# A third weight buffer ahead of a soft mixture of experts, and the first two groups' first stages in a row

### What does this kernel compute?

```python
# token embedding + layernorm, linear attention (12 heads), residual; then, with D=192, N=64 experts, H=768:
def _L0_ffn_ref(x, phi, scale, w1, b1, w2, b2):
    xn = _l2norm(x, axis=2)
    phin = scale * _l2norm(phi, axis=0)
    logits = jnp.einsum('bmd,dnp->bmnp', xn, phin)
    d = jax.nn.softmax(logits, axis=1)
    c = jax.nn.softmax(logits.reshape(b_, m_, n_ * p_), axis=-1).reshape(b_, m_, n_, p_)
    xs = jnp.einsum('bmd,bmnp->bnpd', xn, d)
    h = jax.nn.gelu(jnp.einsum('bnpd,ndh->bnph', xs, w1) + b1[None, :, None, :], approximate=False)
    ys = jnp.einsum('bnph,nhd->bnpd', h, w2) + b2[None, :, None, :]
    return jnp.einsum('bnpd,bmnp->bmd', ys, c)

h = _L0_tok_ref(...)                              # [16, 128, 192]
h = h + _L0_attn_ref(_layernorm(h), Wq, Wk, Wv, Wo)
h = h + _L0_ffn_ref(_layernorm(h), phi, scale, w1, b1, w2, b2)
```

### What was edited?

- `ahead_next`, a third buffer ahead in `late`, takes the tenth pair's w1; it is loaded behind `ahead_w2`, and VectorE copies it into slot 1's w1 part after group 0's bias.
- TensorE runs the first stages of groups 0 and 1 in a row, group 1's into PSUM banks 5 and 6 in place of 0 and 1. The loads into slots 4 to 7 of w1 therefore stand before those into the w2 slots 1 to 3 in the queue.
- `h_sb`, `h_t` and `act_t` become one buffer, the odd rows of `combine_t`; bias and gelu are done in place, and group 1's copies wait for group 0's second stage. The turned logits go to banks 0 and 1.
- The copy of the ninth pair's w2 into slot 0, and the making of `perm` and `bb_of_row`, move in VectorE's order; the permute of group 0 moves behind group 1's transposes.

```diff
--- before.py
+++ after.py
@@ -29,7 +29,7 @@
 W2C = 2 * KT2 * D
 SLOT = W1C + W2C
 EARLY_SLOT = 6
-LATE = 7560
+LATE = 7300
 TABLES = (8000, 128, 2)
 NB = 4
 FIRST = 3
@@ -70,10 +70,13 @@
             return views, at
 
 
-        (logit, by_expert, wide, y_sb0, y_sb1), end = carve(late, 0, [B * NE, NE * B, 4 * S, D, D])
-        assert end <= W1C + W2C, end
-        (h_sb, h_t, act_t, bb_of_row, perm, b2_rows, expert_rows, max_c, den_c, rec_c), end = carve(
-            late, W1C + W2C, [F, F, F, 4, 2 * P, D, P, B, B, B])
+        (y_in, perm, y_sb0, y_sb1, wide, bb_of_row, max_c, den_c, rec_c), end = carve(
+            late, 0, [2 * D, 2 * P, D, D, 4 * S, 4, B, B, B])
+        assert end <= W1C, end
+        (logit, by_expert), end = carve(late, W1C + W2C, [B * NE, NE * B])
+        assert end <= 2 * W1C + W2C, end
+        (b2_rows, expert_rows, par), end = carve(late, 2 * W1C + W2C, [D, P, 2])
         assert end <= LATE, end
         logit = logit.rearrange("p (b n) -> p b n", b=B)
 
@@ -82,17 +85,17 @@
         wide = wide.rearrange("p (i m) -> p i m", i=4)
         perm = perm.rearrange("p (o r) -> p o r", o=2)
 
-        weight_rows = combine_t[:, 1:B:2, :]
-        h_sb = h_sb.rearrange("p (t c) -> p t c", t=KT2)
-        h_t = h_t.rearrange("p (t e b) -> p t e b", t=KT2, e=G)
-        y_in = act_t[:, 0:2 * D]
-        act_t = act_t.rearrange("p (t r) -> p t r", t=KT2)
+        weight_rows = combine_t[:, 0:B:2, :]
+        h_sb = combine_t[:, 1:2 * KT2:2, :]
+        act_t = h_sb
         y_sb = [y_sb0, y_sb1]
         b2_rows = b2_rows[0:NE, :]
 
         ahead_w1 = late[:, 0:W1C].rearrange("p (k f) -> p k f", k=KT1)
         ahead_w2 = late[:, W1C:W1C + W2C].rearrange("p (e t d) -> p e t d", e=2, t=KT2)
+        ahead_next = late[:, W1C + W2C:2 * W1C + W2C].rearrange("p (k f) -> p k f", k=KT1)
 
         def w1_slot(k):
             return ring[:, k * SLOT:k * SLOT + W1C].rearrange("p (k f) -> p k f", k=KT1)
@@ -116,9 +119,9 @@
         assert end <= W1C, end
         (w_o, w_o_rest, yn, yn_t, xn, xn_t, exp_d, disp, disp_t, phi_a, phi_pad, w_pad), end = carve(
             late, W1C, [J * D, J * D, J * D, 3 * S, J * D, 3 * S, S, S, P, J * P, P, 2 * 2 * DB])
-        (stats, mv, var, rs, tmp, eps, log_v, small, par, den_y, rec_y, phi_w), end = carve(
-            late, end, [36, 12, 8, 8, 8, 6, 8, 16, 2, J * H, J * H, 6])
-        assert end <= LATE, end
+        (stats, mv, var, rs, tmp, eps, log_v, small, den_y, rec_y, phi_w), end = carve(
+            late, end, [36, 12, 8, 8, 8, 6, 8, 16, J * H, J * H, 6])
+        assert end <= 2 * W1C + W2C, end
 
         at = EARLY_SLOT * SLOT + 3 * 8 * S
         one_hot = [ring[:, at:at + J * FIRST * S], late[:, W1C + 2 * J * D:W1C + 2 * J * D + J * FIRST * S]]
@@ -168,6 +171,7 @@
         b2_loaded = sem("b2_loaded")
         ahead_w1_loaded = sem("ahead_w1_loaded")
         ahead_w2_loaded = sem("ahead_w2_loaded")
+        ahead_next_loaded = sem("ahead_next_loaded")
         zeroed = sem("zeroed")
         consts_ready = sem("consts_ready")
         par_ready = sem("par_ready")
@@ -311,6 +315,9 @@
             return (5, 6, 7, 2, 3, 5, 6, 7)[n] if g == NG - 2 else (5, 6, 7, 0, 1, 5, 6, 7)[n]
 
 
+        def h_bank(g, part):
+            return (5 if g == 1 else 0) + part
         def at_end(n, scalar):
             return (n % 4 < 2) == scalar
 
@@ -373,22 +380,39 @@
             sp.wait_ge(xs_full, NC)
             sp.dma_start(ahead_w2, w2_pairs[SLOTS]).then_inc(ahead_w2_loaded, 16)
 
-            for g in range(2, NG):
+            sp.dma_start(ahead_next, w1_pairs[SLOTS + 1]).then_inc(ahead_next_loaded, 16)
+            sp.wait_ge(w1_used, 1)
+            load_w1(2, SLOTS + 2)
+            load_w1(3, SLOTS + 3)
+            sp.wait_ge(w1_used, 2)
+            for slot in range(GP, SLOTS):
+                if slot > GP:
+                    sp.wait_ge(w1_loaded[slot - 3], 32)
+                load_w1(slot, SLOTS + slot)
+            sp.wait_ge(w2_used, 1)
+            for slot in range(1, GP):
+                sp.wait_ge(w1_loaded[slot + 4], 32)
+                load_w2(slot, SLOTS + slot)
+            sp.wait_ge(w2_used, 2)
+            for slot in range(GP, SLOTS):
+                sp.wait_ge(w2_loaded[0][slot - 3], 32)
+                load_w2(slot, SLOTS + slot)
+            for g in range(4, NG):
                 i, u = g // 2, g % 2
                 own = range(GP * u, GP * (u + 1))
                 sp.wait_ge(w1_used, g - 1)
                 for slot in own:
                     if slot >= GP * u + 3:
                         sp.wait_ge(w1_loaded[slot - 3], 16 * (i + 1))
-                    if g == 2 and slot == 0:
-                        continue
                     load_w1(slot, i * SLOTS + slot)
                 sp.wait_ge(w2_used, g - 1)
                 if g < NG - 1:
                     for slot in own:
                         sp.wait_ge(w1_loaded[slot], 16 * (i + 1))
-                        if g == 2 and slot == 0:
-                            continue
                         load_w2(slot, i * SLOTS + slot)
                 else:
                     for half in range(2):
@@ -731,7 +755,7 @@
             def turn_logits():
                 pe.wait_ge(stashed, NC)
                 for c in range(NC):
-                    ins = turn(pe, psum[:, 5 + c // 4, (c % 4) * P:(c % 4 + 1) * P], combine_t[:, J * c, :], P)
+                    ins = turn(pe, psum[:, c // 4, (c % 4) * P:(c % 4 + 1) * P], combine_t[:, J * c, :], P)
                 ins.then_inc(logits_turned, 1)
 
             def turn_combine():
@@ -785,6 +809,25 @@
                     ins = mm(psum[:, 4, e * D:(e + 1) * D], expert_rows[0:NE, :], b2_rows, e == 0, False)
                 ins.then_inc(b2_added, 1)
 
+            def first_stage(g):
+                i, u = g // 2, g % 2
+                pe.wait_ge(group_ready, 2 * (g + 1))
+                if g == 0:
+                    pe.wait_ge(last_placed, 2)
+                if g == SOFT + 1:
+                    pe.wait_ge(log_c_ready, 1)
+                for k in range(GP):
+                    pe.wait_ge(w1_loaded[GP * u + k], 16 * (i + 1))
+                for kt in range(KT1):
+                    for part in range(2):
+                        for k in range(GP):
+                            ins = mm(psum[32 * k:32 * k + 32, h_bank(g, part), 0:F // 2], group_slots[:, u, kt, k, :],
+                                     w1_slot(GP * u + k)[:, kt, part * (F // 2):(part + 1) * (F // 2)],
+                                     kt == 0, kt == KT1 - 1)
+                ins.then_inc(w1_used, 1)
+            first_stage(0)
             for g in range(NG):
                 i, u = g // 2, g % 2
                 if g == NG - 1:
@@ -794,19 +837,12 @@
                 elif g > SOFT + 1:
 
                     pe.wait_ge(added, (g - 2) * NC + 5)
-                pe.wait_ge(group_ready, 2 * (g + 1))
                 if g == 0:
-                    pe.wait_ge(last_placed, 2)
-                for k in range(GP):
-                    pe.wait_ge(w1_loaded[GP * u + k], 16 * (i + 1))
-                for kt in range(KT1):
-                    for part in range(2):
-                        for k in range(GP):
-                            ins = mm(psum[32 * k:32 * k + 32, part, 0:F // 2], group_slots[:, u, kt, k, :],
-                                     w1_slot(GP * u + k)[:, kt, part * (F // 2):(part + 1) * (F // 2)],
-                                     kt == 0, kt == KT1 - 1)
-                ins.then_inc(w1_used, 1)
-                if 0 < g < NG - 1:
+                    first_stage(1)
+                elif g > 1:
+                    first_stage(g)
+                if 1 < g < NG - 1:
                     permute(g - 1)
                 if g == NG - 1:
                     rows_under(g, 0)
@@ -821,6 +857,8 @@
                     ins = turn(pe, psum[:, 2 + t // 4, (t % 4) * P:(t % 4 + 1) * P], h_sb[:, t, :], P)
                     if t in (3, KT2 - 1):
                         ins.then_inc(h_turned, 1)
+                if g == 1:
+                    permute(0)
                 if g == SOFT + 1:
                     turn_combine()
                 if SOFT < g < NG - 1:
@@ -1180,36 +1218,46 @@
                     dve.tensor_tensor(rows, rows, psum[:, sum_bank(g, n), 0:J * D].rearrange("p (j d) -> p j d", j=J),
                                       ALU.add).then_inc(added, 1)
 
-            turned_logits = psum[:, 5:7, :].rearrange("p k (b n) -> p (k b) n", n=NE)
+            turned_logits = psum[:, 0:2, :].rearrange("p k (b n) -> p (k b) n", n=NE)
 
             choose_experts(0)
-            for e in range(2):
-                to = perm[:, e, :].rearrange("p (y v e h j) -> p y h v e j", y=2, v=2, e=G, h=2)
-                of = ident.rearrange("p (e y h v j) -> p y h v e j", e=G, y=2, h=2, v=2)
-                for y in range(2):
-                    for h in range(2):
```

(37 more changed lines are left out.)

### Where does the old version spend its time?

How to read it: one execution, slowest core, us unless ns; L and a number is a source line. 1 busy time by engine, 2 the same in 40 slices (tenths; PEclk the granted TensorE clock), 3 DMA queues, 4 the chain that set the end, 5 groups by cost and what they waited for, 6 DMA issues and landing times.

```text
span 294.5 us, 6342 instructions
## 1 busy us (share of the span) xinstructions
PE 241.9 (82%) x2577; PEld 152.0 (52%) x2577; DVE 167.6 (57%) x495; ACT 102.8 (35%) x255; POOL 62.7 (21%) x78
## 2 busy tenths in 40 slices
PE   1967889999999999998989959688774773789990
PEld 1945566687877878556245434344331331344450
DVE  6786969789897975863345644355440440535302
ACT  1014565757668585723223350020200200200211
POOL 4748785866404000000100000000000000000000
PEclk9999799999999999998699995899996897999997
DMA  4579287674970000099599999999999999999916
GB/s 82 163 174 340 41 297 207 244 253 139 342 300 3 3 1 2 2 382 414 174 350 381 424 423 408 421 419 411 417 422 413 417 420 411 416 422 398 383 39 214
DMA packets 22077, 82.26 MB, mean 279 GB/s; under 512 B 2560, under 2 KB 8416, under 8 KB 17952
## 3 DMA queue, kind: packets, MB, share of 16 engines
q1 hardware_dynamic: 18192, 78.37, 68.0%
q0 software_dynamic: 2208, 2.56, 4.3%
q10 hardware_dynamic: 1648, 0.94, 1.2%
HBM read 80.09 MB, written 1.77 MB: 278 GB/s over the span
## 4 chain that ended last, share of the span: by engine, by line
PE 44%; DMA 33%; DVE 12%; ACT 5%; issue 3%; SPq 1%; DVEq 0%; ACTq 0%
PE psum L493 38%; DMA ring<-in_L_ffn_w_dram 32%; PE psum L272 5%; DVE late L883 2%; DVE ring L878 2%; ACT ring L1304 2%; DVE hidden L1180 1%; DMA ring<-in_mask_BS_i_dram 1%; ACT late L1421 1%; ACT ring L1291 1%; DVE late L910 1%; DVE late L1085 1%; DVE hidden L963 1%; DVE late L956 1%; DVE hidden L888 1%
## 5 line engine op out<-in xcount | busy, mean ns | idle before, releaser
L493 PE MATMUL psum<-late 32*128 32x192 f32 (+5 forms) x608 | 60.7, 326 | 15.1 <-DVE hidden L1180 10.2
L493 PE MATMUL psum<-ring 128*32 128x128 f32 (+5 forms) x908 | 62.1, 322 | 5.7 <-ACT ring L1304 2.4
L493 PEld LDWEIGHTS psum<-late 32*128 32x128 f32 (+3 forms) x608 | 44.1, 188 | 33.6 <-DVE hidden L1180 12.8
L493 PEld LDWEIGHTS psum<-ring 128*32 128x32 f32 (+3 forms) x908 | 42.6, 147 | 18.5 <-issue 6.7
L493 PE MATMUL psum<-ring,group_slots 128*32 128x384 f32 x384 | 38.7, 559 | 11.7 <-DMA ring<-in_L_ffn_w_dram 11.0
L493 PE MATMUL psum<-ring,late 128*32 128x384 f32 (+2 forms) x428 | 45.4, 500 | 1.5 <-ACT late L1427 1.4
L1180 DVE TENSOR_TENSOR hidden<-hidden,psum 128x384 f32<-128x384 f32 x60 | 29.2, 550 | 26.4 <-PE psum L493 26.1
L1199 DVE COPY late<-psum 128x384 f32<-128x384 f32 x8 | 7.9, 983 | 48.6 <-PE psum L493 48.6
L878 DVE SCALAR_TENSOR_TENSOR ring<-ring,late 128x512 f32<-128x512 f32 x48 | 31.7, 701 | 6.8 <-ACT ring L1304 5.7
L487 POOL COPY group_slots<-slots_t 64x192 f32<-64x192 f32 (+1 forms) x16 | 5.5, 346 | 134.0 <-PE psum L493 87.2
L493 PEld LDWEIGHTS psum<-ring,group_slots 128*32 128x32 f32 x384 | 14.3, 124 | 35.1 <-issue 33.5
(11 more groups left out here) (121 smaller groups left out, 224.2 us busy)
## 6 DMA issues: line engine op xcount, KB each, us to landing
ring<-in_L_ffn_w_dram SPq DMA_DIRECT2D x58, 1152.0 KB, 10.8
ring<-in_L_ffn_w_dram SPq DMA_DIRECT2D x8, 576.0 KB, 6.0
late<-in_L_ffn_w_dram SPq DMA_DIRECT2D x2, 1152.0 KB, 9.0
out_dram<-hidden SPq DMA_DIRECT2D x4, 384.0 KB, 3.8
late<-in_L_tok_tok_table_dram,late POOLq DMA_INDIRECT x16, 3.4
ring<-in_L_tok_type_table_dram SPq DMA_DIRECT2D x1, 192.0 KB, 3.1
pos_type_table<-ring SPq DMA_DIRECT2D x1, 192.0 KB, 1.9
ring<-in_L_attn_Wq_dram SPq DMA_DIRECT2D x2, 96.0 KB
```

The lines of the kernel that those rows point to most:

```text
L493: return pe.matmul(to, of, by, start=start, stop=stop, skip_group_check=True)
```

### How long did it take before?

| | before |
|---|---|
| time, median of 3 runs | 297.69 us (294.92 to 298.63) |
| profiled execution: its own time | 296.2 us |
| profiled execution: span | 294.5 us |
| TensorE busy (matmul) | 241.9 us, 82% |
| VectorE busy | 167.6 us, 57% |
| ScalarE busy | 102.8 us, 35% |
| DMA | 82.26 MB, mean 279 GB/s |
| chain that ended last | PE 44%, DMA 33%, VectorE 12%, ScalarE 5% |

### What was predicted before the run?

The prediction took the kernel to be bound by the stream of expert weights, 2.82 us per transfer. From 297.7 us it took 2.8 us for the filled hole and 1.8 us for the denser start: 293.1 us, range 289.9 to 296.8.

### What happened to the run time?

New time over old: 0.9898, so faster.

| | before | after |
|---|---|---|
| time, median of 20 runs each | 297.62 us (294.92 to 299.08) | 293.44 us (292.38 to 296.72) |
| ratio | | 0.9898, 95% interval 0.9873 to 0.9922 |
| profiled execution: its own time, span | 296.2 us, 294.5 us | 293.26 us, 291.5 us |
| TensorE, VectorE, ScalarE busy | 241.9, 167.6, 102.8 us | 241.4, 168.5, 102.5 us |
| DMA | 82.26 MB | 82.26 MB |

The kernel became about 1.0% faster. The ratio stands for 3.0 us and the two spans differ by 3.0 us; the medians are 4.2 us apart, but the runs of either kernel scatter over some 4 us. The work of the engines is the same to within 1 us.

The account below looks back on a forecast made before the run.

Parts of the forecast that it names:

- the denser start: Behind group 0's first stage: of 5.2 us lost by the seventh load, about 3 us stay, 1.8 us are regained.
- A transfer in the hole: Before group 0's first stage ends, the third buffer moves one transfer into the queue's hole: 2.8 us off the end.
- TensorE pays nothing at the end: Group 0's second stage slips 4.1 us, group 1 waits about 1 us for copies; later groups catch up, no end cost.
- The rival: Group 2's softmax and spread work releases w2 slots too late: 8 us hole, about 301 us; over 2% slower 0.05.
- That the end waits for the stream: In the last group's second stage, the last half starts at 281.76 us, when its weights land; the stream reaches the end.

### Why was the prediction right in time, and where its terms were off?

**The main cause.** The time fell by 1.0% (ratio 0.9898, interval 0.9873 to 0.9922, about 3.0 us), because the stream of expert weights, 46 transfers of 1152 KB behind group 0's first stage before and 45 after, is what the later groups wait for, and it now runs 3.0 us earlier: the seventh group's first stage, which waits for a load, starts at 244.39 us in place of 247.39 us. The larger part is the transfer that the third buffer moved into the hole, the last microseconds before group 0's first stage ends, in which the kernel before has nothing to load. With that buffer alone taken away again the stream stood 1.9 us later, counted from the end of group 0's first stage, and the ratio was 0.9984 (0.9952 to 1.0017), which can't be told from no gain. The rest is the denser start, 0.7 to 1.0 us for the two first stages in a row, and some 0.4 us for what else was changed.

**A transfer in the hole: the mechanism was right, the size too large.** The forecast put one transfer, 2.8 us, into a hole in front of the stream. The hole filled as foreseen, from 149 to 427 GB/s in the 4 us before group 0's first stage ends. But the buffer was worth 1.9 us only. For half of the missing 0.9 us a cause was found that the forecast did not see: with the ninth and tenth pairs' w1 already on the chip, only two slots are left to load when that stage ends, and the next are released 3.8 us later. Without the third buffer three loads go out at once and the rate from 4 to 8 us behind the stage is 431 GB/s, against 369 with it. Issuing two in place of three in the kernel without the buffer cost 0.5 us. The other 0.4 us is open. The ahead load that still runs when the stage ends is some 0.08 MB or 0.2 us of it, by an estimate from the slices of the row below. And in the stretch from 4 to 8 us the DMA engines were as busy at 369 GB/s as at 412 in the kernel without the buffer and with two loads first, which issues its loads at the same times behind the stage (0.99 in both). A packet of 9216 bytes took 395 ns on average against 352. Why, no run shows.

**A wait that fell away, at which the forecast put nothing.** The kernel before also had only two loads out at that point, since its third waits for VectorE's copy of the ninth pair's w1 into slot 0, done at 150.66 us, 4.0 us behind the stage. After the change that wait is gone. With the third buffer and the moved stage both taken away again, three loads go out within 1.3 us and the stream stood 0.4 us earlier than before, which would fit the 0.5 us that the opposite step cost; the ratio of 0.9993 (0.9954 to 1.0032) can't tell it from zero. So against the kernel before, the third buffer and this give 2.3 us together, for the 2.8 us of the forecast.

**The denser start: right in kind, about twice too large.** The forecast took the seventh load's landing, 24.9 us after the first issue where seven transfers cost 19.7, called 5.2 us lost and counted 1.8 us as regained. With the two first stages in a row alone, beside the same kernel without them, the stream gained 0.7 us, and a part of that may be a lower clock in one of the two profiles. With the third buffer in both the difference was 1.0 us (and 0.9898 against 0.9945 in the ratio, with intervals that touch). The step that failed is reading a load's time to landing as lost bandwidth. In the first 24 us behind group 0's first stage 9.08 MB were moved, while the seven loads are 8.26 MB: the loads behind them were already under way. The bytes say what could be had: before the change the first 16 us moved 5.68 MB, where 418 GB/s would be 6.69 MB. That is 2.4 us short, of which 1.5 us lie in the first 4 us (260 GB/s) and stay there after (269 GB/s). This is start-up: in the slices of 0.4 us from 146 us on, the rate after goes to 0 and needs 2 us to come back, although a load was issued at 146.64 us.

```profile
GB/s 415 346 64 0 138 230 253 369 461 392 438 415 392 254 323 392 323 438 461 346 415 369 415 392 461 369 461 392 392 438 438 438 461 415 392 438 415 438 484 415
```

The Trainium skill, "DMA: Bandwidth & Descriptors", section "Anatomy of one DMA", puts a fixed cost of about 2.0 us on a DMA of the path that it measured there, which is not this queue's. The page lays most of it to the confirmation behind the last byte; the row above shows a cost in front of the data, about 1 us without any behind the issue and 2 us until the full rate. By that figure and the page's 436 GB/s a lone load of 1.18 MB would take an estimated 4.7 us; the first load here landed 5.33 us after its issue, with a second one in flight.

**The sum, and the luck in it.** The sum was 2.8 + 1.8 = 4.6 us; the ratio gives 3.0. Step by step from the kernel before, by the same marks, it is 0.4 us for what else was changed (not to be told from zero: their ratio is 0.9993, 0.9954 to 1.0032), 0.7 for the order and 1.9 for the buffer, 3.0 us in all. The two terms don't eat each other up: the buffer gives 1.7 us in the old order and 1.9 us in the new one. Each is smaller than was forecast. The predicted 293.1 us lies close to the measured median of 293.44 us partly by luck: the median of the 20 runs before and that of the 20 runs after differ by 4.2 us, 1.2 us more than the ratio and the traces show.

**TensorE pays nothing at the end: right.** The forecast let group 0's second stage slip by 4.1 us and group 1's come out near its old time. Group 0's slipped by 2.7 us (149.87 to 152.56 us), since its copies now run beneath group 1's first stage; group 1's starts at 160.73 us (161.51 before), and the wait for its copies left TensorE idle for 0.28 us where 1 us was foreseen. VectorE's two slot copies, 1.35 us each, are done at 154.6 us. The rival, a new hole of 8 us from group 2's softmax and spread work, did not appear: from 163 to 240 us no stretch looked at has less than 402 GB/s.

**That the end waits for the stream: only just.** The forecast had the last half of the last group's second stage start at 281.76 us when its weights land. They landed at 281.63 us, but TensorE was busy until 281.66 us: its own chain, which begins with the seventh group's first stage, ended with the loads to within 0.03 us. After the change the last half waits 0.31 us for its load. The stream's 3.0 us came through because TensorE's chain, too, begins with a load. Where TensorE's clock is lower in this stretch, its chain is the later one: in the run without the third buffer and with two loads first, the granted clock from 245 to 255 us was 0.68 (0.90 after), and the end of the execution came 49.8 us behind the seventh group's start in place of 47.1 us.

### What carries over to other kernels?

Where a stream of loads sets the end, look for holes in front of it, and value a filled hole at one transfer less what the filling takes from the queue: count how many loads can go out at the moment the stream starts, and when the next slots come free. Value a thin stretch by its missing bytes at the steady rate, never by the time to landing, since that takes later loads, already under way, for nothing, and holds a start-up: six of the seven traces moved 253 to 271 GB/s in the first 4 us, whether two loads were issued or three. (In the seventh an ahead load was still running.) Look, too, for waits that fall away in passing. And before counting a gain of the stream in full, see which chain runs beside it to the end.

### What did the runs show of the hardware that was not expected?

The granted clock of TensorE differs from run to run at the same place. Group 0's first stage ran at the lower of the two levels (a granted clock of 0.50, 1.2 GHz) for part of its length, after a stretch in which TensorE had waited for the router's small steps, and its 48 matmuls took 6.17 us before the change (granted clock 0.75 in the last 4 us) and 4.67 us in the kernel after with the third buffer and the moved stage both taken away (0.94). The stage is the same in both, and it releases the stream's first loads, so the stream's start moves by up to 1.5 us with the clock alone. With the third buffer the hole is covered for about 7 us (the stage starts at 140.39 us and the rate falls at 147.2 us), so less should hang on this clock; that was not tested by itself.

A stretch in which the DMA engines are fully busy need not move its full rate: with a DMA share of 0.99 to 1.03 the stretches behind the start moved from 364 to 435 GB/s.
